# One addition of a decoder layer moves from VectorE to GpSimd, and a small copy becomes a reduction

### Which function is being tuned?

```python
def _L0_attn_ref(x, Wq, Wk, Wv, Wo):        # causal self-attention, 16 heads, 32 channels each
...
    probs = jax.nn.softmax(scores, axis=-1)
...
    return out @ Wo

def _L0_xattn_ref(q, k, v):
...
    qh = q.reshape(B, S, NHEADS, hd)
    kh = k.reshape(B, S, NHEADS, hd)
    vh = v.reshape(B, S, NHEADS, hd)
    scores = jnp.einsum('bsqd,bskd->bsqk', qh, kh) / math.sqrt(hd)
    mask = jnp.tril(jnp.ones((NHEADS, NHEADS), dtype=bool))
...
    attn = jax.nn.softmax(scores, axis=-1)
    out = jnp.einsum('bsqk,bskd->bsqd', attn, vh)

x = x + _L0_attn_ref(_layernorm(x), Wq, Wk, Wv, Wo)
x = x + _L0_xattn_ref(_layernorm(x), ctx_1024, ctx_1024)
x = x + _L0_ffn_ref(_layernorm(x), kernel, bias, a, b)
```

### What was edited?

GpSimd does the addition of `head_out` to `x2`. In groups 1 to 3 it stands in GpSimd's order ahead of the normalisation of the next tile; in group 0 it stands after the products with the values, behind the wait for ScalarE's copy. The wait of GpSimd for `hpv_sum` comes with it. The copy of four maxima becomes a minimum over an axis of length one, with the same result. For the last tile of the pipeline, VectorE waits in its own tail for GpSimd's addition before it writes `head_out` again.

```diff
@@ vector, counters
-            n_pv, n_kept, n_norm = turn.count(NT), turn.count(1), turn.count(NT)
+            n_pv, n_norm = turn.count(NT), turn.count(NT)
@@ vector, body
                                 vec.tensor_reduce(neg_max[:, ring, :, 2], seg_max[:, :, 0:3], axis=AX_X, op=ALU.min)
-                                vec.tensor_copy(neg_max[:, ring, :, 0], seg_max[:, :, 3]).then_inc(max_ready, 1)
+                                vec.tensor_reduce(neg_max[:, ring, :, 0], seg_max[:, :, 3:4], axis=AX_X,
+                                                  op=ALU.min).then_inc(max_ready, 1)
...
-                        if added and n == (6 if g == 0 else 4):
-                            t = added[1]
-                            if t == 0:
-
-                                dve.wait_ge(x1_kept, n_kept.up())
-                            dve.wait_ge(hpv_sum, n_pv.now())
-                            vec.tensor_tensor(x2[:, t, :], x2[:, t, :], head_out[:, :], ALU.add).then_inc(x2_ready, 1)
@@ vector, end_first_tile
                 dve.wait_ge(ln_done[1], LN_PARTS * LAST)
+                dve.wait_ge(x2_ready, n_pv.now(1))
                 value_sums(range(CHUNKS)).then_inc(hpv_sum, 1)
@@ gpsimd, counters and a new function
+            n_kept, n_added = turn.count(1), turn.count(NT)
...
+            def add_to_x2(t):
+                pool.wait_ge(hpv_sum, n_added.up())
+                gp.tensor_tensor(x2[:, t, :], x2[:, t, :], head_out[:, :], ALU.add).then_inc(x2_ready, 1)
@@ gpsimd, body
                         ln_coefficients(1)
+                    if added and added[1] > 0:
+                        add_to_x2(added[1])
                     if attended:
...
                         last.then_inc(hpv_prod, 1)
+                    if added and added[1] == 0:
+
+                        pool.wait_ge(x1_kept, n_kept.up())
+                        add_to_x2(0)
                     if scored:
```

### What did one profiled run look like?

One profiled execution on the slowest core, in us unless ns is written; L12 is line 12 of the kernel. 1 busy time (PEld: TensorE's weight loads), 2 busy tenths in 40 slices (PEclk: granted clock), 3 DMA queues, 4 the chain that ended last, 5 costly groups with the idle time before them and its releaser, 6 DMA issues.

```text
span 819.2 us, 16261 instructions
## 1 busy us (share of the span) xinstructions
PE 769.2 (94%) x5757; PEld 528.7 (65%) x5757; DVE 631.8 (77%) x1251; ACT 402.6 (49%) x760; POOL 472.8 (58%) x428
## 2 busy tenths in 40 slices
PE   8788999999999999999999999999999997998998
PEld 7555565765566566666666666665766674477996
DVE  3544555457769897899879997999788989699874
ACT  5123555555555466646746573646464556542111
POOL 5000000031966789677868686878876796976442
PEclk9997999999999999999999999999999999999999
DMA  5886666866685668566756675667567670100001
GB/s 186 111 104 89 94 78 84 136 84 85 86 136 78 91 85 135 71 91 105 92 100 89 103 92 100 88 103 95 85 86 110 85 110 8 60 14 7 33 14 39
DMA packets 47982, 70.56 MB, mean 86 GB/s; under 512 B 4898, under 2 KB 22579, under 8 KB 47923
## 3 DMA queue, kind: packets, MB, share of 16 engines
q1 hardware_dynamic: 46898, 69.52, 56.7%
q10 hardware_dynamic: 1024, 0.26, 0.2%
HBM read 14.98 MB, written 4.19 MB: 23 GB/s over the span
## 4 chain that ended last, share of the span: by engine, by line
PE 59%; DMA 18%; DVE 13%; issue 4%; ACT 3%; POOL 1%; SPq 1%; ACTq 0%; DVEq 0%; POOLq 0%
PE misc L524 21%; DMA stack_k<-k_lo 17%; PE exp_bank L524 15%; PE acc_bank L524 10%; PE max_bank L524 9%; PE sum_bank L524 3%; DVE neg_max L1225 2%; DVE score_rows L1237 2%; DVE seg_max L1225 1%; DVE ln_raw L1203 1%; SPq L455 1%; DVE head_out L1237 1%; ACT max_row L903 1%; PE misc L574 1%; DVE k_lo L1231 1%
## 5 line engine op out<-in xcount | busy, mean ns | idle before, releaser
L950 ACT ACTIVATE probs<-exp_bank 128x512 f32<-128x512 f32 x320 | 188.4, 592 | 199.6 <-PE exp_bank L524 196.8
L1225 DVE TENSOR_REDUCE neg_max<-max_bank 128x1 f32<-128x512 f32 (+1 forms) x192 | 130.2, 683 | 88.9 <-PE max_bank L524 88.0
L1600 POOL TENSOR_TENSOR prod<-head_probs,ctx_sb 128x256 f32<-128x256 f32 (+1 forms) x100 | 185.0, 1883 | 2.2 <-POOL head_probs L1595 0.5
L524 PE MATMUL max_bank<-stack_k,stack_q 96*128 96x384 f32 (+3 forms) x512 | 155.2, 364 | 16.7 <-DMA stack_k<-k_lo 9.4
L524 PE MATMUL acc_bank<-probs,values 128*32 128x512 f32 (+3 forms) x1024 | 158.5, 447 | 4.1 <-ACT log_sum L961 2.1
L314 POOL TENSOR_TENSOR prod<-x1n,ctx_sb 128x256 f32<-128x256 f32 (+1 forms) x104 | 158.8, 1558 | 4.3 <-ACT x1n L910 4.3
L524 PE MATMUL sum_bank<-probs,ones 128*32 128x512 f32 (+3 forms) x1024 | 157.8, 444 | 0.0
L524 PE MATMUL exp_bank<-stack_q,stack_k 97*128 97x384 f32 (+3 forms) x512 | 149.3, 354 | 2.0 <-DVE wf_lo L1195 1.3
L524 PEld LDWEIGHTS exp_bank<-stack_q,stack_k 97*128 97x128 f32 x512 | 83.9, 194 | 56.4 <-issue 27.4
L1540 POOL TENSOR_TENSOR ln_var<-ln_mv,eps 128x4 f32<-128x4 f32 x21 | 4.4, 212 | 196.1 <-DVE ln_mv L1211 196.1
L1225 DVE TENSOR_REDUCE seg_max<-max_bank 128x4 f32<-128x512 f32 x128 | 86.8, 683 | 29.6 <-PE max_bank L524 27.8
(11 more groups left out here) (185 smaller groups left out, 1413.4 us busy)
## 6 DMA issues: line engine op xcount, KB each, us to landing
stack_q<-q_hi SPq DMA_DIRECT2D x64, 256.0 KB, 5.1
stack_k<-k_hi SPq DMA_DIRECT2D x64, 256.0 KB, 9.5
stack_q<-q_lo SPq DMA_DIRECT2D x32, 256.0 KB, 7.0
stack_k<-k_lo SPq DMA_DIRECT2D x32, 256.0 KB, 10.8
x_in<-in_x SPq DMA_DIRECT2D x9, 512.0 KB, 5.5
ctx_sb<-in_ctx SPq DMA_DIRECT2D x32, 128.0 KB, 3.1
x<-in_x SPq DMA_DIRECT2D x7, 512.0 KB, 10.1
out<-y_sb SPq DMA_DIRECT2D x5, 512.0 KB, 3.3
```

What stands on the lines that cost most here:

```text
L524: return nc.tensor.matmul(*args, **kw)
L950: nc.scalar.activation(probs[:, (UNITS * g + n) % PTR, :], exp_bank[n % 2][:, :], ACT.Exp, scale=SCALE).then_inc(exp_done, 1)
L1225: vec.tensor_reduce(o, v, axis=AX_X, op=ALU.max, negate=True).then_inc(max_taken, 1)
L1600: last = gp.tensor_tensor(pv_prod[:, COFF[j]:COFF[j + 1]].rearrange("p (q d k) -> p q d k", q=4, k=keys), head_probs[:, 4 * j:4 * j + 4, N ...
```

### What were the times without the change?

| | before |
|---|---|
| median of 3 runs | 820.2 us (820.03 to 820.55) |
| span of the profiled execution | 819.2 us |
| TensorE matmul busy | 769.2 us (94%) |
| VectorE busy | 631.8 us (77%) |
| GpSimd busy | 472.8 us (58%) |
| ScalarE busy | 402.6 us (49%) |

### Faster or slower?

The kernel needs nearly the same time, 0.23% less.

| | before | after |
|---|---|---|
| median, 20 runs of each | 820.91 us (818.57 to 824.47) | 819.12 us (817.20 to 820.55) |
| ratio, 95% interval | | 0.9977 (0.9968 to 0.9987) |
| span of the profiled execution | 819.2 us | 818.8 us |
| TensorE matmul busy | 769.2 us | 767.2 us |
| VectorE busy | 631.8 us | 604.7 us |

The kernel became 0.23% faster: 0.0023 x 820.9 = 1.9 us, between 1.1 and 2.6 us by the interval. VectorE is busy 27.1 us less, GpSimd 12.6 us more. Of 27 us, 2 reach the end.

The account below looks back on a forecast made before the run. TensorE was taken to bound the eight batches, VectorE second, and the heads' chain the last groups. 820.2 - 2 (maxima waits) - 1 (671 to 728 us) + 0.5 (GpSimd) = 817.7 us, range 815.0 to 820.7.

Parts of the forecast that it names:

- VectorE instructions held up beside GpSimd's: VectorE: addition and copy average 934 and 487 ns against shortest 415 and 160; these stretched instructions go away.
- row maxima out of PSUM keep to 0.69 us beside the products: VectorE: maxima read from PSUM kept to 0.69 us beside GpSimd's products, where the addition at 448.39 took 2.33 us.
- TensorE bounds the batches, so little of some 32 us reaches the end: Eight batches: TensorE busy 72.66 of 76 us, VectorE 67.00; some 32 us less on VectorE, little reaching the end.
- About 2 us back from TensorE's waits for the maxima: TensorE's waits for VectorE's maxima, 2.1, 0.7 and 0.7 us: about 2 us expected back.
- The additions fit on GpSimd, 0.5 us for all: GpSimd: 24 additions of about 0.63 us, 15 us, fit in 59.4 us of waiting for heads' row maxima; 0.5 us charged.
- The drain, perhaps 1 us: Between 671 and 728 us, where the chain runs through VectorE: perhaps 1 us more gained.
- The way to the other side, GpSimd's later products hold the mask addition: Last four groups: products end 0.6 us later, chain slips 0.6 us each, 822.5 us; slower by over 0.2%: chance 0.13.

### Why was the prediction right, and where its steps missed?

The forecast was 817.7 us from 820.2 us, that is 0.30% less, for a sum of 2 us from the batches, 1 us from the drain and 0.5 us charged for GpSimd. The kernel became 0.23% faster (interval 0.13 to 0.32%), from a median of 820.91 to 819.12 us. The direction and the mechanism, VectorE instructions held up beside GpSimd's, were right. That the total came out so near is in part luck: GpSimd's cost was three times what was charged, and what the batches gained ahead of this cost was more than forecast.

**The main cause.** VectorE's addition and copy, whose operands all lie in SBUF, were held up while GpSimd ran an instruction with operands in SBUF, and a few of the held ones stood in TensorE's way or, behind the batches, on the chain that ended last. In the kernel before, the timeline shows one addition from 448.39 to 450.72 us, beside a GpSimd product from 448.22 to 450.44 us: 2.33 us instead of 0.415. Here is that product, and the one beside the copy that took 1.61 us from 672.29 us, in the view of GpSimd in the kernel before:

```profile
448.22 2.22 POOL L1600 TENSOR_TENSOR prod<-head_probs,ctx_sb 128x768 f32<-128x768 f32 x1
...
672.08 1.80 POOL L314 TENSOR_TENSOR prod<-x1n,ctx_sb 128x768 f32<-128x768 f32 x1
```

It is so throughout the trace before: 19 of the 24 additions took 508 ns or more, the other five at most 442 ns, and each of the 19 ended 0.28 to 0.29 us after the end of a GpSimd instruction that ran when it began; 16 of the 32 copies took 451 ns or more, the others at most 170 ns, and each of the 16 ended 0.03 us after such an end.

Two experiments show that holding, not work, is what counted. Progress is compared by how much earlier than in the kernel before the same instruction starts, with the difference at 221 us, ahead of the first of these additions, taken off (the lead). With a reduction of 401 ns in the addition's place on VectorE (9.6 us of work), the lead stayed within 0.2 us of the changed kernel's at all four places that were compared, the end of the batches (672 us) and of the last groups (738 us) among them. With an addition of two SBUF tiles there, at an average of 998 ns, the kernel was 0.44% slower than before. It was 4.1 us behind the one with the reduction at the end of the batches, with the clock at its upper level in both, and 5.6 us at 738 us, with two falls of its clock behind 672 us and none of the other's. Of the two parts the addition is the larger as far as the runs tell: moved alone it gave 1.4 us by 672 us, the copy alone 0.2 us, and an estimate that takes all runs at equal granted clock gives 2.4 us and 0.6 us in total, each give or take 0.9 us.

The Trainium skill, page "SBUF — State Buffer", section "Who interferes with whom", says that a VectorE instruction with two SBUF inputs contends with a GpSimd instruction that reads SBUF, that copies can take the pair of ports that the two engines share, and that `tensor_reduce` never contends on this chip. The traces agree: additions of 415 to 2354 ns and copies of 160 to 1876 ns before, reductions of four values at an average of 152 ns after, and the reductions of 128x256 in the addition's place between 359 and 410 ns. The forecast also read that row maxima out of PSUM keep to 0.69 us beside the products. The row that it named, at 455.40 us, stands behind their end (446.02 + 7.46 = 453.48 us); the reading holds for another, at 450.65 us, which took 0.68 us inside them.

**"TensorE bounds the batches, so little of some 32 us reaches the end": right.** VectorE's busy time fell by 27 us and the time by 1.9 us. The copy shows it best: in the version with the copy alone replaced, the instruction took 10.8 us less in all, and 0.2 us of progress was gained up to 672 us.

**"About 2 us back from TensorE's waits for the maxima": the size was off, 2.7 us ahead of GpSimd's cost and 1.1 us behind it.** Those waits did go, from 3.5 us (2.1, 0.7 and 0.7) to 0.4. But in the same view the waits for the DMA into the stacks rose from 2.4 to 5.1 us and those for `x2t_lo` from 2.2 to 3.8 us. The lists of waits can't be added up to a gain, since the next thing that TensorE needs is not ready sooner by as much. By 306 us, in the first full batch, 1.0 us was gained; up to 672 us it came to 1.1 us, and that is after the 1.6 us of the step below. Each batch gains and gives back: by the starts of TensorE's own instructions the lead rises from 0.8 us at 437 us to 1.8 us at 474 us, falls to 1.4 us at 478.6 us, where TensorE waits 0.8 instead of 0.4 us for the DMA into the stack, and to 1.0 us at 522.5 us, where it waits 0.9 instead of 0.5 us for `x2t_lo`. The gain does not show as less waiting: between 221 and 672 us TensorE's idle time rose by 1.7 us and its busy time fell by 2.8 us, and the ends of matmuls, from which both are counted, are modelled.

**"The additions fit on GpSimd, 0.5 us for all": this step failed.** In the batches they fit in GpSimd's idle time, which was ample (51.3 us of waiting for the row maxima of the heads was left), but they push its products later, and those hold VectorE's next addition of SBUF tiles, the small one that adds the mask among a token's heads to its scores. In group 1 of a batch, before the change, the mask addition started at 435.44 us, after GpSimd's products had ended at 435.36 us, and took 0.21 us; TensorE waited 0.55 us for `x2t_lo` behind it. After the change it started in the last half microsecond of the products (430.72 + 2.93 = 433.65 us). Timeline of DVE and PE after:

```profile
433.08 0.65 DVE L1330 TENSOR_TENSOR score_rows<-score_rows,head_mask 128x64 f32<-128x64 f32 x1
433.65 0.68 DVE L1338 TENSOR_TENSOR x2t_lo<-misc,x2t_hi 128x512 fp32r<-128x512 f32 x1
...
434.38 0.38 PE L524 MATMUL misc<-w_hi,xt_hi 128*128 128x256 f32 x1 [0.98 <-DVE x2t_lo L1338]
```

That is 0.4 us more per batch, 1.6 us over the four such waits seen. It goes with the dose: with GpSimd's addition done twice the waits were 6.3 us and the kernel was 0.29% slower than before; with the mask addition taken out they were 2.2 us, and TensorE was 1.8 us further at 672 us than in the changed kernel. In the drain the moved addition itself stands once, at 695.47 us for 0.76 us, on the chain that ended last.

**"The drain, perhaps 1 us": right in kind; of the 1.6 us in the pair of traces, 1.0 us is the held instructions' and 0.6 us came with the clock.** The drain is the stretch in which the last groups run out, 672 to 738 us of the kernel before. The 1.0 us came with the copy alone replaced: the copy at 672.29 us took 1.61 us in front of work of VectorE that the chain then went through, its successor 0.15 us. The other 0.6 us arose between 697 and 704 us of the kernel before. There the kernel before ran 3.4 us with TensorE's clock at its lower level (from 695.8 us), and so did the kernel with the copy alone replaced, while the changed kernel's clock stayed up. With the addition alone moved the drain gained 0.7 us up to 684 us, as the same copy took 0.85 us there, and lost it again behind, with a mask addition of 2.83 us and two falls of the clock. So what the addition gives in the drain stays open, and also whether the change keeps the clock up there.

**"The way to the other side, GpSimd's later products hold the mask addition": the mechanism is real, in another place.** It was forecast for the last four groups at 0.6 us each (820.2 + 4 x 0.6 is 822.6 us; 822.5 was written). In the drain the mask additions came out shorter instead (1.81 and 2.55 us before, 0.75 and 0.45 after); in group 1 of the batches it took the 0.4 us each time. The first of the two goes with the clock: it took 1.81 to 2.99 us in the five executions whose clock had fallen shortly before (the kernel before, the copy alone, the addition alone, an addition on both engines, GpSimd's addition twice) and 0.75 and 0.74 us in the two whose clock had not. The second gave back what it saved: the first of VectorE's small products behind it took 2.46 us after, held up to the end of the same product of GpSimd, and 0.25 us before.

What the runs leave open: the changed kernel's drain has one trace, and after 738 us the granted clock decided between executions. In that trace its mean was 0.57 over 776 to 780 us with TensorE busy throughout, and no experiment here was made to tell why it fell. Nor was one made on the longer wait for the stacks' DMA.

### What carries over to other kernels?

When an instruction's mean is far above its minimum, look at what the neighbour engine runs beside it before moving it: here only the held part cost anything, and 401 ns of reduction in the same place cost nothing. Ask of each held instruction what stands behind it: 32 copies of 487 ns were worth about 1 us by the markers, and most of that was one copy. Before a difference between two traces is put down to a change, look whether the granted clock fell in one of them and not in the other: one spell of 3.4 us made up 0.6 of 1.6 us here. And when work is added to GpSimd, check which of VectorE's two-input SBUF instructions its products will now overlap; idle time on GpSimd is not the measure.

### What was not expected of the hardware?

The same addition costs 415 ns at its shortest on VectorE and 733 ns on GpSimd, whose 24 stayed within 712 to 761 ns: in these runs VectorE was held up far more than GpSimd. A copy of a single column (line 1209) took 154 ns on average and wasn't held up even inside GpSimd's products, at 448.04 us before, where the addition at 448.39 us was. And with GpSimd's addition done twice, two waits of TensorE of 1.59 us each were followed by spells at the lower clock, and about 1.5 us more was lost each time, nearly as much as the wait itself. Two waits of 1.62 and 1.52 us in the same trace were followed by none, so a small wait may cost double, but need not.
